# A graph network step on one core: histogram shared between VectorE and ScalarE, x[target] stores spaced, step 4 of the dense pass in three of four ticks

## The diff under test

- Histogram: ScalarE forms the tiles of 98 of the 392 columns (9 before msg_base, 89 after it), VectorE those of the other 294, now as "less than" steps (twice 0 or 1) beside ScalarE's signs; the sum is halved and differenced after. The index columns are split before the sort. The messages' MLP passes are handed out over the sort.
- x[target] stores: 41 groups before stage A, not 47; the other eight spaced over its first 16 units. Row gathers are consumed from unit 28 on, not 12.
- Step 2 in stage A: 59 units, not 49, so stage A has 157 units instead of 147, and the dense units behind it are 470 instead of 490 (78 of step 2, 196 each of steps 3 and 4).
- Step 4's units run in three of four ticks; 106 fall into the slot ticks and 90 behind them (before: 122 and 74). For them VectorE no longer adds n: TensorE sums (h - n) z, n and x in PSUM.
- Units behind the slot ticks alternate between PSUM banks that the slots have left; in ScalarE's order the turned copy of a unit now comes ahead of the copy back of an earlier one.
- The layer norm of the slots takes a pair of groups in four ticks, not three.

```diff
-ROW_AT = 12
-ROW_STEP = 43
-XI_BEFORE = 47
-XI_UNIT = 5
+ROW_AT = 28
+ROW_STEP = 41
+XI_BEFORE = 41
+XI_AT = 1
+XI_STEP = 36
+HIST_EARLY = 9
+HIST_DVE = (TILES - HIST_EARLY) * 10 // 13
+HIST_ACT = TILES - HIST_DVE
 def a_units():
-    units = [(1, 0), (1, 1), (1, 2), (2, 0)]
-    for j in range(4, A_TILES + 2, 2):
-        units += [(1, i) for i in (j - 1, j) if i < A_TILES] + [(2, j - 2)]
+    units, at, due, j = [], {}, [], 0
+    while j < A_TILES or due:
+        late = due and len(units) - at[due[0]] >= 3
+        if late and (units[-1][0] == 1 or len(units) - at[due[0]] >= 4 or j == A_TILES):
+            units.append((2, due.pop(0)))
+        elif j < A_TILES:
+            at[j] = len(units)
+            units.append((1, j))
+            if j % 5 not in (1, 3):
+                due.append(j)
+            j += 1
+        else:
+            units.append((2, due.pop(0)))
     return units
 def dense_units():
-    units = [(2, j) for j in range(B_TILES) if j // 2 % 2 == 1]
+    units = [(2, j) for j in range(B_TILES) if j // 2 % 5 in (1, 3)]
     return units + [(3, j) for j in range(B_TILES)] + [(4, j) for j in range(B_TILES)]
...
+        UNIT_AT = [tick for tick in range(len(TICK)) if tick < NB or tick % 4 != 3]
+        UNIT_AT += range(len(TICK), len(TICK) + ND - len(UNIT_AT))
+        FREE = next(m for m in range(ND) if UNIT_AT[m] >= len(TICK) + 3)
+        def turn_bank(m):
+            return bank[7][:, BW:2 * BW] if m < FREE else bank[1 + m % 2][:, 0:BW]
+        def back_bank(m):
+            return bank[7][:, 0:BW] if m < FREE else bank[3 + m % 2][:, 0:BW]
+        def cand_bank(m):
+            return bank[6] if m < FREE or m % 2 == 0 else bank[0]
...
-            p, r = divmod(tick - NORM_AT, 3)
+            p, r = divmod(tick - NORM_AT, 4)
...
-                while xi_at < (i // 2 - 1 if i < MLP_SORT else 22 + 5 * (i - MLP_SORT) // 2):
+                while xi_at < i // 2 - 1:
                     store_xi(xi_at)
                     xi_at += 1
...
-                if n >= XI_UNIT and xi_at < GROUPS:
+                if xi_at < GROUPS and n >= XI_AT + XI_STEP * (xi_at - XI_BEFORE) // 16:
                     store_xi(xi_at)
                     xi_at += 1
...
             def back_b(m):
-                pe.wait_ge(S["b_h"], m + 1)
+                if m < NB:
+                    pe.wait_ge(S["b_h"], m + 1)
+                else:
+                    pe.wait_ge(S["b_gated"], m + 1)
...
-                        nc.tensor.matmul(bank[7][:, cols], Db[m % 3][:, cols], center_pair[:, :], start=True, stop=False)
-                        mm = nc.tensor.matmul(bank[7][:, cols], xTb[m % 4][:, cols], center_pair[:, :], start=False, stop=True)
+                        nc.tensor.matmul(back_bank(m)[:, cols], Rb[m % 4][:, cols], center_pair[:, :], start=True, stop=False)
+                        nc.tensor.matmul(back_bank(m)[:, cols], xTb[m % 4][:, cols], center_pair[:, :], start=False, stop=False)
+                        mm = nc.tensor.matmul(back_bank(m)[:, cols], Db[m % 3][:, cols], center_pair[:, :], start=False, stop=True)
...
         def _(act):
+            def signs(a):
+                if a >= 3:
+                    act.wait_ge(S["signs_used"], a - 2)
+                nc.scalar.activation(act_sq[a % 2], iota_hi, ACT.Square, bias=hi_f[:, a:a + 1], scale=-1.0).then_inc(S["hi_squared"], 1)
+                nc.scalar.activation(act_lo[a % 3], iota_lo, ACT.Sign, bias=lo_f[:, a:a + 1], scale=-1.0)
+                act.wait_ge(S["hi_squared"], a + 1)
+                nc.scalar.activation(act_hi[a % 3], act_sq[a % 2], ACT.Relu, bias=ones_f[:, 0:1], scale=-1.0).then_inc(S["signs_ready"], 1)
...
-                if 4 <= tick < ND + 4:
-                    copy_back_b(tick - 4)
-                if tick < ND:
-                    copy_turn_b(tick)
+                if unit_at(tick) is not None:
+                    copy_turn_b(unit_at(tick))
+                if unit_at(tick - 4) is not None:
+                    copy_back_b(unit_at(tick - 4))
...
-            for c in range(TILES):
-                if c >= NOL:
-                    dve.wait_ge(S["ones_used"], c - NOL + 1)
-                TS(one_hi[c % 4], iota_hi, hi_f[:, c:c + 1], None, ALU.is_equal)
-                TS(one_lo[c % NOL], iota_lo, lo_f[:, c:c + 1], None, ALU.is_equal).then_inc(S["ones_ready"], 1)
-                if c == 8:
+            for d in range(HIST_DVE):
+                c = HIST_ACT + d
+                if d >= NOL:
+                    dve.wait_ge(S["ones_used"], d - NOL + 1)
+                if d >= 1 and d % 2 == 0:
+                    dve.wait_ge(S["ones_ready"], d)
+                TS(one_hi[d % 4], iota_hi, hi_f[:, c:c + 1], None, ALU.is_equal)
+                TS(one_lo[d % NOL], iota_lo, lo_f[:, c:c + 1], 2.0, ALU.is_lt, ALU.mult).then_inc(S["ones_ready"], 1)
+                if d == 8:
                     save_mask()
...
-                if 2 <= tick < ND + 2:
-                    add_b(tick - 2)
+                if m2 is not None and m2 < NB:
+                    add_b(m2)
```

More of the change, by code:

```diff
@@ L48 @@
 LO = A_TILES * 8
+LO1 = LO + 1
 NEWTON_OPS = 10
@@ L199, in gnn_program @@
         map_f = carve(LO)
[L200 to L203, removed]
         one_hi = [carve(P, BF16) for b in range(4)]
-        one_lo = [carve(LO, BF16) for b in range(NOL)]
+        one_lo = [carve(LO1, BF16) for b in range(NOL)]
         assert at[0] <= sort_end, (at[0], sort_end)
@@ L229, in gnn_program @@
         over = at[0]
+        at[0] = 3 * GW
+        iota_lo = carve(LO1, F16)
+        iota_hi = carve(P, F16)
+        hi_f = carve(TILES)
+        lo_f = carve(TILES)
+        sum_f = carve(LO1)
+        assert at[0] <= over, (at[0], over)
+        at[0] = over
         R = [carve(GW) for b in range(2)]
@@ L235, in gnn_program @@
         cnt_f = carve(LO)
-        acc_f = carve(LO)
+        acc_f = carve(LO1)
         node_f = carve(LO)
+        act_lo = [carve(LO1, BF16) for b in range(3)]
+        act_hi = [carve(P, BF16) for b in range(3)]
+        act_sq = [carve(P, BF16) for b in range(2)]
+        map_end = at[0]
+        at[0] -= 3 * ((LO1 + 1) // 2) + 3 * HID + P
         pos_i = carve(LO, I32)
         pos_a = carve(LO, I32)
+        at[0] = max(at[0], map_end)
         s8 = carve(A_TILES)
@@ L254, in gnn_program @@
         xTb = [carve(BW) for b in range(4)]
-        Rb = [carve(BW) for b in range(3)]
+        Rb = [carve(BW) for b in range(4)]
         Zb = [carve(BW) for b in range(3)]
@@ L324, in turn_list @@
                     k ^= 1
-            return res + [(kk[k], 0), (pp[p], 0)]
+            return res + [kk[k], pp[p]]
         TURNS = turn_list()
-        MLP_FIRST = 5
-        MLP_SORT = MLP_FIRST + sum(w for _, w in TURNS)
-        MLP_TILES = (TILES - 16) // (GROUPS + 1 - MLP_SORT)
+        assert len(TURNS) == len(MLP_TURNS)
+        LO_HALVES = ((0, LO // 2), (LO // 2, LO1 - LO // 2))
         ROW_TICK = {ROW_AT + ROW_STEP * g // 16: g for g in range(GROUPS)}
@@ L345, in gnn_program, with unit_at, units_to, norm_group_at @@
         AT = {k: tick for tick, k in enumerate(TICK) if k is not None}
+        UNIT_AT = [tick for tick in range(len(TICK)) if tick < NB or tick % 4 != 3]
+        UNIT_AT += range(len(TICK), len(TICK) + ND - len(UNIT_AT))
+        UNIT = {tick: m for m, tick in enumerate(UNIT_AT)}
+        def unit_at(tick):
+            return UNIT.get(tick)
+        def units_to(tick):
+            return sum(1 for at in UNIT_AT if at <= tick)
+        FREE = next(m for m in range(ND) if UNIT_AT[m] >= len(TICK) + 3)
[5 more added lines that the diff above has]
+            return bank[6] if m < FREE or m % 2 == 0 else bank[0]
+        def norm_group_at(tick):
+            m = UNIT.get(tick)
+            return (m - NB) // 4 if m is not None and m >= NB and (m - NB) % 4 == 3 else None
         def slot_at(tick):
             return TICK[tick] if 0 <= tick < len(TICK) else None
-        DENSE_TICKS = ND + 12
-        TICKS = max(len(TICK) + 4, DENSE_TICKS, NORM_AT + 3 * PAIRS + 1)
+        DENSE_TICKS = UNIT_AT[-1] + 13
+        TICKS = max(len(TICK) + 4, DENSE_TICKS, NORM_AT + 4 * PAIRS + 1)
         def center_at(tick):
-            p, r = divmod(tick - NORM_AT, 3)
+            p, r = divmod(tick - NORM_AT, 4)
             g = 2 * p + r
@@ L538, in _ @@
             load_mask(0)
-            for m in range(3):
-                load_dense(m)
+            for tick in range(3):
+                load_dense(unit_at(tick))
             for tick in range(TICKS):
@@ L548, in _ @@
                     load_mask(k // 2 + 1)
[L549 to L555, removed]
+                m = unit_at(tick + 3)
+                if m is not None:
+                    load_dense(m)
+                m = unit_at(tick - 4)
+                if m is not None and m < NB:
+                    store_dense(m)
+                q = norm_group_at(tick - 9)
+                if q is not None:
                     if q >= 1:
@@ L686, in mlp, with count_act, count_dve @@
```

(137 more changed lines are left out.)

105 lines of the change are left out of this document (47 added, 58 removed).

## The computation

```python
i, j = src, dst                                    # target, source of a message
msg_base = relu(edge_attr @ W1.T + b1) @ W2.T + b2
h = x
for _ in range(4):
    agg = segment_sum(msg_base * h[j], i, num_segments=N)
    h = gru_cell(agg, h)                           # r, z, n gates; h = (1 - z) * n + z * h
out = layernorm(x + h)
```

## Baseline

| what | before |
|---|---|
| median of 3 runs | 3803.62 us (3793.54 to 3814.59) |
| the profiled execution, its span | 3795.85 us, 3794.1 us |
| granted TensorE clock, mean | 0.945 |
| busy: TensorE, VectorE, ScalarE, GpSimd | 83%, 86%, 59%, 73% |
| last one-hot tile of the histogram ends on VectorE | 469.7 us |
| GpSimd: gathers of x[target] | 5.5 to 529.3 us |
| GpSimd: gathers of edge rows | 542.4 to 1038.5 us |
| GpSimd: gathers from xm (slot step 1) begin | 1066.6 us |
| GpSimd: scatter to the output | 3247.0 to 3788.2 us |
| last `pre_b` of a dense unit starts on VectorE | 3730.7 us |

### Its profile

One profiled execution on the slowest core, in us unless ns is written; L12 is line 12 of the kernel. 1 busy time (PEld: TensorE's weight loads), 2 busy tenths in 40 slices (PEclk: granted clock), 3 DMA queues, 4 the chain that ended last, 5 costly groups with the idle time before them and its releaser, 6 DMA issues. The chain is left out here.

```text
span 3794.1 us, 59515 instructions
## 1 busy us (share of the span) xinstructions
PE 3136.6 (83%) x15249; PEld 2229.6 (59%) x15249; DVE 3253.1 (86%) x8099; ACT 2255.5 (59%) x5539; POOL 2762.0 (73%) x2757
## 2 busy tenths in 40 slices
PE   5769969999979888888888888899899998766662
PEld 3432234444457777677777677777777777544552
DVE  7889957777779999889999899998899999998883
ACT  2210048888867666666666666666666666544452
POOL 7787767777757777577777577776676666777776
PEclk8679979999989999999999999999999999888886
DMA  6966668888856666566666566666555444333331
GB/s 97 127 82 74 78 146 244 239 239 243 238 140 162 150 154 154 145 148 153 153 151 151 139 152 152 151 158 151 140 135 133 133 132 131 104 117 115 112 109 54
DMA packets 714045, 548.80 MB, mean 145 GB/s; under 512 B 434422, under 2 KB 590673, under 8 KB 713711
## 3 DMA queue, kind: packets, MB, share of 16 engines
q1 hardware_dynamic: 625903, 444.35, 46.4%
q0 software_dynamic: 87808, 100.64, 13.7%
HBM read 328.56 MB, written 218.81 MB: 144 GB/s over the span
## 5 line engine op out<-in xcount | busy, mean ns | idle before, releaser
L593 POOL DMA_INDIRECT early<-table,src_row x1176 | 1177.0, 1001 | 499.0 <-issue 371.7
L803 PE MATMUL psum<-gate_w,early 128*128 128x256 f32 x3136 | 744.5, 380 | 0.0
L803 PEld LDWEIGHTS psum<-gate_w,early 128*128 128x128 f32 x3136 | 599.6, 191 | 119.6 <-issue 1.9
L820 PE MATMUL psum<-dense,gate_pair 128*128 128x256 f32 x1960 | 529.5, 393 | 168.4 <-ACT dense L966 168.4
L820 PEld LDWEIGHTS psum<-dense,gate_pair 128*128 128x128 f32 x1960 | 364.5, 193 | 257.4 <-ACT dense L966 209.8
L1357 DVE TENSOR_TENSOR_SCAN early<-early,psum 64x512 f32<-64x512 f32 x392 | 495.9, 1265 | 14.1 <-PE psum L790 12.4
L660 POOL DMA_INDIRECT out_dram<-msgb,rep_idx x392 | 413.9, 1056 | 127.6 <-issue 127.6
L593 POOL DMA_INDIRECT early<-xm,src_node x392 | 384.9, 982 | 147.3 <-issue 119.2
L593 POOL DMA_INDIRECT msgb<-x_dram,early x392 | 404.7, 1032 | 119.4 <-issue 119.4
L593 POOL DMA_INDIRECT early<-edge_rows,edge_idx x392 | 376.9, 961 | 132.3 <-issue 125.9
L827 PE MATMUL psum<-dense,gate_pair 128*128 128x256 f32 x980 | 334.8, 425 | 152.1 <-DVE dense L1400 150.1
(11 more groups left out here) (198 smaller groups left out, 6906.3 us busy)
## 6 DMA issues: line engine op xcount, KB each, us to landing
dense<-table SPq DMA_DIRECT2D x487, 128.0 KB
early<-run_mask SPq DMA_DIRECT2D x196, 256.0 KB
table<-early SPq DMA_DIRECT2D x147, 256.0 KB
early<-table SPq DMA_DIRECT2D x147, 256.0 KB
table<-dense SPq DMA_DIRECT2D x146, 256.0 KB, 4.0
table<-dense SPq DMA_DIRECT2D x292, 128.0 KB
xm<-dense SPq DMA_DIRECT2D x98, 260.0 KB, 4.5
early<-slot_x SPq DMA_DIRECT2D x98, 256.0 KB, 2.9
```

Of the source, the lines that this page charges most:

```text
L593: pool.indirect_dma_start(out=o, out_offset=None, in_=rows, in_offset=bass.IndirectOffsetOnAxis(ap=idx, axis=0)).then_inc(s, 16)
L803: mm = nc.tensor.matmul(slot_gates[k % 2][:, u, :], X[k % 2][:, u * P:(u + 1) * P], gate_w[:, :], start=False, stop=(u == 3), skip_group_c ...
L820: mm = nc.tensor.matmul(bank[5][:, g * BW:(g + 1) * BW], gate_pair[:, g * P:(g + 1) * P], hTb[m % 3], start=True, stop=True)
```

## Expected

Three stretches were taken to set the end: step 1 of the dense pass (stage A), the slot ticks and GpSimd's row scatter. The terms -20 - 75 + 3 gave -92 us, so 3712 us, range 3670 to 3755.

## Timing with the edit

About level: a run takes 0.23% less time than it did.

The kernel after takes 3790.89 us (median of 20 runs), the kernel before 3800.56 us in the same comparison (20 runs): ratio 0.9977, 95% interval 0.9968 to 0.9987. It is faster by 0.23%, far less than forecast. All ratios here compare fast executions alone. The profiled execution of after took 3801.42 us, 11 us more than its median, so in the two profiles the ends differ by +5.5 us where the medians differ by -10 us; a stage's difference of less than about 15 us is not read as more than a hint.

The account below looks back on a forecast made before the run.

Parts of the forecast that it names:

- Stage A: Step 1 of the dense pass: steady run begins 60 us earlier, ten more units give 35 us back, net -20 us.
- ten more units: In the dense pass's step 1: TensorE spends 2.8 us on one unit's gates, about 0.7 on the rest, so 35 us.
- Its start: Steady run of units begins near 460 instead of 520 us, through ScalarE's quarter of the histogram and spread x[target] stores.
- The cap by GpSimd's row gathers: Beside the dense pass's step 1: GpSimd's own gathers, back to back up to 1038 us, cap the rest of the gain.
- Slot ticks: Roughly 110 to 120 ticks carrying step 4: 2.8 us saved per four ticks, -75 us; ticks beside steps 2, 3 unchanged.
- GpSimd's own 21 us: Ticks carrying step 4: GpSimd's gathers become the limit, 1.32 us each, 21 us for four ticks instead of 23.9.
- Tail: Behind the slot ticks: 90 units take 480 to 520 us, just hidden by 541 us of scatter; +3 us for a late last pair.
- The way to slower that I named: 90 units at 6.8 us take 612 us, last scatter waits some 80 us: about 3830 us; slower given 0.04.

## Afterwards

### Why the prediction was wrong

The forecast was 3712 us, 2.4% faster; the kernel takes 3790.89 us, ratio 0.9977 (0.9968 to 0.9987). The main cause of this outcome: what the slot ticks beside step 4 won, 45 us (their gathers took 577 us before and 532 us after), was mostly taken back ahead of them, because stage A, on whose last store of xm the slots wait, ended later by 33 us. It had ten more units, in a worse order, and started too little earlier. With the old split of step 2 (49 of its units in stage A, not 59) put back alone, and all else of the change kept, the kernel took 3763.32 us, ratio 0.9922 (0.9891 to 0.9953), the slots started 34 us earlier and the scatter 51 us earlier.

Point by point:

- **Stage A, forecast -20 us, profile +33 us. This is the step that failed most.** That ten more units cost about 35 us was right: ten at the 3.8 us of the old spacing are 38 us. Two terms beside it failed.
  - *Its start.* I had it 60 us earlier, from 98 histogram tiles fewer at 0.5 us for VectorE and stores that no longer block. It was 26 us earlier (494.4 instead of 520.0 us), and the histogram itself ended only 8 us earlier. The stores did stop blocking: the second unit followed the first by 6.6 us, not by 22.8 us as before. The sort ahead of it ended 12 us later (first tile at 270 instead of 258 us; VectorE's waits for the turned keys grew from 21.1 to 38.8 us, with 41 passes of the messages' MLP between the turns, not 36; that these passes caused it is not shown). And a tile no longer cost 0.5 us: 294 tiles took 191 us, 0.65 us each, where 392 had taken 211 us, 0.54 each. The cause is a new wait of VectorE for its own tile, before every second one. With that wait alone taken away the tiles took 156 us, 0.53 us each, and the histogram ended at 422 us. I put no price on this wait. It is not a mere loss, though: without it GpSimd's gathers of x[target], which run beside the tiles, came every 1.50 us instead of 1.25 us, and in one execution a single gather lasted 141.7 us, until VectorE's last tile had ended. Without the wait six of eight executions gave a ratio of 0.9924 (0.9901 to 0.9947), but two took 3889 and 3897 us, so that the mean of all eight, 3799 us, is no gain.
  - *Its order.* I priced the units by their work alone. With step 2 at three of five, three step 1 units follow each other in 17 places behind the twentieth unit, and there the spacing is 4.9 us instead of 3.8 us, 19 us in all. With an order that never has three (and one unit of step 2 fewer) the slots started 20 us earlier and the ratio was 0.9943 (0.9921 to 0.9964). In 14 of the 17 places ScalarE waits for the store of xm out of one of two buffers; with the better order this wait came twice in the whole run (1.6 us) instead of 17 times (15.5 us).
- **The cap by GpSimd's row gathers, which I named as a limit of this stage, didn't bind.** GpSimd waited 24 us for xm after its last row (before: 28 us). With the old schedule of those rows and of the stores of x[target] put back alone, the row gathers ended 47 us earlier and the slots started 1 us earlier. The cap is real behind it: with the old split of step 2 the row gathers ended at 1063.3 us and the slots' first gather came 2 us later.
- **Slot ticks, forecast -75 us, profile -33 us.** Direction and mechanism held: with step 4 put back into every tick the kernel took 3851.06 us, and the gathers of slot step 4 took 572 us again. The size was off twice. (Its own sum gives more than -75: 110 to 120 ticks at 2.8 us for four are 77 to 84 us.) I took four ticks to fall to GpSimd's own 21 us; 532 us for 98 ticks are 21.7 us for four, since GpSimd still waits 30 us for VectorE to form messages (69 before), so -45 us instead of some -68. And I gave a gain to the ticks of slot step 3 that carry step 4's units. There are more of them now (step 4 begins at tick 274, not 294), and slot steps 1 to 3 and their pauses took 12 us more in the profile instead of less. Two runs bear on it: with step 4 in every tick slot step 3 took 16 us longer than with three of four, so the saving is there; and with the old split, where step 4 begins at tick 294, slot steps 1 to 3 took 1596 us, not 1615, so the earlier begin probably spends it. No run moved that begin alone.
- **Tail, forecast hidden, and it was.** The 90 units left end with the last `pre_b` at 3704 us, the scatter at 3794 us with 547 us of back to back scatter (forecast 541). The way to slower that I named, a tail at 6.8 us a unit, didn't happen: it ran at 4.4 us a unit (`pre_b` from 3311.5 to 3703.9 us). The 6.8 us was no pace of the kernel before either: its 74 units behind the slot ticks ran from 3323.8 to 3730.7 us, 5.6 us a unit. With more units it would have begun to be late: 105 of them, in the run with the old split, made the stretch from the scatter's start to the end 11 us longer.

On the wait: the Trainium skill, in VectorE: DVE Perf Modes, section "The DRAIN you can't avoid", says that in a chain of eight copies a semaphore after each cost nothing over one after the last, since the next operation waits for the pipe to empty; it adds that a next operation that is not held starts earlier. This case's traces show the second: without the wait an operation of 0.23 us was followed 0.16 us after its start by the next, and two tiles took 1.26 us with one wait for the engine's own result and 1.02 us without. The measurement decides here.

### What to carry to other kernels

A stage to which work is moved must be asked which chain ends it: here the relief of a later stage (45 us) was paid for by a stage whose last unit the rest waited for. When the order of units with different needs (a load of x and a store of xm with step 1, neither with step 2) changes, count the longest run of the needy kind against the number of buffers, and price the run, not the mean. A wait of an engine for its own result has a price: look for new ones in a diff before a tile's old time is used in the sum. And before such a wait is taken out, look at what its pause lets through: here GpSimd's gathers, which came every 1.25 us with it and lasted up to 141.7 us without.

### What the runs showed of the hardware

VectorE's small operations overlap at their ends: two of 0.23 and 0.41 us take 0.51 us together, and one wait for its own result in four operations adds 0.24 us to 1.02 us. A stream of such operations without a pause held up GpSimd's gathers: one lasted 141.7 us and ended with the stream, and one in the kernel before lasted 18.5 us and ended in the stream's first pause of 1.22 us. With VectorE's wait in every four operations no gather beside the tiles took over 1.2 us. Why a gather stands for so long in one execution and is only slower in another (1.22 us, not 0.94 us) isn't shown. GpSimd's gathers of 128 rows came every 1.25 us in the median, with rows of 65, 129 or 64 words alike (xm, edge rows, x); 392 of them took 507 to 511 us in slot steps 1 to 3, so here their number counted and not their size.
